# First attention of a decoder layer: queries and keys turned before they are split, scores in three wide passes, the causal mask added by a TensorE product

**Trace summary.** How to read it: one execution, slowest core, us unless ns; L and a number is a source line. 1 busy time by engine, 2 the same in 40 slices (tenths; PEclk the granted TensorE clock), 3 DMA queues, 4 the chain that set the end, 5 groups by cost and what they waited for, 6 DMA issues and landing times.

```text
span 782.3 us, 13562 instructions
## 1 busy us (share of the span) xinstructions
PE 756.1 (97%) x4809; PEld 646.6 (83%) x4809; DVE 535.1 (68%) x1019; ACT 289.5 (37%) x620; POOL 388.4 (50%) x377
## 2 busy tenths in 40 slices
PE   6799999999999999999999999999999999999996
PEld 4588888898888888888888888888888888888874
DVE  4889999986666665665656557556655655577777
ACT  4666666643232323322232233222322323233435
POOL 7766766783644534463444445354444624443203
PEclk9999999999999999999999999999999999999999
DMA  7800004022353222222332322233232222141002
GB/s 185 214 18 18 17 17 125 5 70 72 84 144 93 55 54 82 55 54 63 92 86 54 80 54 54 54 80 78 61 103 54 54 54 81 28 113 22 3 0 108
DMA packets 107875, 53.55 MB, mean 68 GB/s; under 512 B 80448, under 2 KB 96960, under 8 KB 107840
## 3 DMA queue, kind: packets, MB, share of 16 engines
q1 hardware_dynamic: 107008, 51.51, 25.6%
q10 hardware_dynamic: 576, 1.05, 0.4%
q0 software_dynamic: 256, 0.52, 0.3%
HBM read 32.62 MB, written 2.10 MB: 44 GB/s over the span
## 4 chain that ended last, share of the span: by engine, by line
PE 81%; DVE 9%; POOL 4%; issue 3%; DMA 1%; ACT 1%; SPq 0%; DVEq 0%; POOLq 0%
PE bank L761 23%; PE bank L697 22%; PE bank L507 13%; PE s_bank L773 7%; DVE arena_r L1660 3%; PE bank L531 2%; PE bank L745 2%; DVE small L1756 2%; PE bank L919 2%; PE bank L586 2%; POOL arena_f L1429 1%; PE s_bank L745 1%; POOL arena_f L1424 1%; DVE arena_f L1744 1%; DMA arena_f<-in_L_attn_Wo 1%
## 5 line engine op out<-in xcount | busy, mean ns | idle before, releaser
L761 PE MATMUL bank<-arena_r 128*128 128x512 f32 x768 | 192.0, 399 | 0.0
L697 PE MATMUL bank<-arena_r 128*128 128x512 f32 x720 | 185.3, 400 | 0.5 <-DVE arena_r L1660 0.5
L1028 ACT ACTIVATE arena_r<-bank 128x256 fp32r<-128x256 f32 (+2 forms) x217 | 96.1, 471 | 191.6 <-PE bank L728 105.7
L761 PEld LDWEIGHTS bank<-arena_r 128*128 128x128 f32 x768 | 139.7, 188 | 27.4
L697 PEld LDWEIGHTS bank<-arena_r 128*128 128x128 f32 x720 | 130.8, 188 | 29.6 <-DVE arena_r L1660 0.8
L507 PE MATMUL bank<-arena_r 128*128 128x256 f32 (+1 forms) x1056 | 147.4, 295 | 1.3 <-DVE arena_r L1660 0.6
L507 PEld LDWEIGHTS bank<-arena_r 128*128 128x128 f32 x1056 | 137.5, 191 | 9.2 <-DVE arena_r L1660 2.4
L1660 DVE TENSOR_TENSOR arena_r<-bank,arena_r 128x256 fp32r<-128x256 f32 (+2 forms) x185 | 88.8, 497 | 46.5 <-ACT arena_r L1028 45.4
L1501 POOL TENSOR_TENSOR arena_f<-arena_f 128x512 f32<-128x512 f32 x30 | 39.2, 1305 | 110.2 <-DVE arena_f L1849 110.2
L1898 DVE COPY_PREDICATED arena_f<-mask_i,small 128x512 f32<-128x512 int32 x32 | 41.6, 1301 | 52.2 <-ACT arena_f L1028 52.2
L1866 DVE TENSOR_TENSOR arena_f<-bank,arena_f 128x512 f32<-128x512 f32 x64 | 43.8, 685 | 42.6 <-PE bank L761 42.5
(11 more groups left out here) (160 smaller groups left out, 1112.0 us busy)
## 6 DMA issues: line engine op xcount, KB each, us to landing
arena_f<-arena_f SPq DMA_DIRECT2D x120, 128.0 KB, 2.5
arena_f<-in_L_xattn_Wo SPq DMA_DIRECT2D x8, 1024.0 KB, 5.6
arena_f<-in_L_xattn_Wq SPq DMA_DIRECT2D x14, 512.0 KB, 4.0
arena_f<-in_x SPq DMA_DIRECT2D x8, 256.0 KB, 3.0
arena_f<-in_x SPq DMA_DIRECT2D x1, 2048.0 KB, 10.4
arena_f<-in_L_xattn_Wk SPq DMA_DIRECT2D x8, 256.0 KB, 3.0
arena_f<-in_L_xattn_Wv SPq DMA_DIRECT2D x8, 256.0 KB, 3.3
arena_f<-in_ctx SPq DMA_DIRECT2D x8, 256.0 KB, 3.1
```

Source lines behind the costliest of these rows:

```text
L697: mm = pe.matmul(BQ2[f][:], w2q_s[a][:, e, j, f, :], xT[b][:, e, tok], start=(e == 0 and n == 0), stop=(e == EC - 1 and n == 2))
L761: mm = pe.matmul(BO2[i][:], at2[a][:, h, i * P:(i + 1) * P], w2o_s[b][:, h, :], start=(h == 0 and n == 0), stop=(h == HG - 1 and n == 2))
L1028: act.activation(dst, src, ACT.Copy).then_inc(done, 1)
```

**Old kernel.**

- median of the timed runs: 788.21 us
- the profiled execution: its time, its span: 784.15 us, 782.3 us
- TensorE (PE) busy: 756.1 us, 97% of the span
- VectorE (DVE) busy: 535.1 us, 68%
- GpSimd (POOL) busy: 388.4 us, 50%
- ScalarE (ACT) busy: 289.5 us, 37%
- chain that ended last: PE 81%, DVE 9%, POOL 4%
- granted clock of TensorE: 0.996 of full speed

**Computes.**

```python
xq = (x @ Wq).reshape(b, s, 32, 16); xk = (x @ Wk).reshape(b, s, 8, 16); xv = (x @ Wv).reshape(b, s, 8, 16)
xq = apply_rotary_emb(xq)
xk = apply_rotary_emb(xk)
xk = jnp.repeat(xk, 4, axis=2)
xv = jnp.repeat(xv, 4, axis=2)
scores = jnp.einsum('bqhd,bkhd->bhqk', xq, xk) / math.sqrt(16)
causal = jnp.tril(jnp.ones((s, s), dtype=bool))
scores = jnp.where(causal[None, None], scores, -jnp.inf)
probs = jax.nn.softmax(scores.astype(jnp.float32), axis=-1)
out = jnp.einsum('bhqk,bkhd->bqhd', probs, xv).reshape(b, s, 512)
return out @ Wo
...
x = _layernorm(x + attention(x, ...))
x = _layernorm(x + cross_attention(x, ctx, ...))   # 32 heads of width 128, 8 key heads
x = _layernorm(x + ffn(x, ...))
```

**Change tried.**

- Queries and keys are turned as they are (float32), and then split. The columns of Wq are put in another order when it is split, by number of the head within its group (`by_turn`), so that four transposes turn a tile's queries, one for each of the four heads of a group, with 8 groups x 16 in the rows.
- Keys are spread by GpSimd's sum into a zeroed tile such that its four turned blocks are block-diagonal in the groups: for each row half (four groups), four blocks of 64 keys, each with the 16 rows of its own group filled.
- A score unit is then three passes of 256 columns for each of the two batches, with 64 rows, in place of eight products of 64 columns.
- Ahead of them one product of 512 columns with 64 rows (`rows_q` by `bars`) writes 0 or -2^120 into each place of the unit, and the passes add to it. The predicated copy becomes a ScalarE copy.
- Order changes follow on all engines; the probabilities' buffers and the rows of Wo's product are indexed by head number.

The diff, cut to its core:

```diff
-NEG1 = -1e38
+BAR = -2.0 ** 120
...
+        spread = f1.take(4 * 144)
+        spread_k = cut(spread, i=4, x=144)[:, :, 0:P].rearrange("p i (g r) -> p i g r", g=2)[:, :, :, 0:D1]
...
-            def qk_stage(t, first):
-                pe.wait_ge(s_ql, t + 1)
-                if isinstance(t, int) and t == 1:
-                    pe.wait_ge(r_table, 1)
-                for j, (kind, n) in enumerate((("q", 0), ("q", 1), ("k", 0), ("q", 2), ("q", 3), ("k", 1))):
-                    if j == 2:
-                        pe.wait_ge(s_kl, t + 1)
-                    if j >= 3:
-                        pe.wait_ge(s_qke, 6 * t + j - 2)
-                    elif j > 0 and not first:
-                        pe.wait_ge(s_pl, 4 * t - 2 + j)
-                    for i in range(4):
-                        m = 4 * n + i
-                        src = f32(stack_q[:, 2 * m:2 * m + 2, :].rearrange("p h r -> p (h r)")) \
-                            if kind == "q" else f32(stack_k[:, m, :])
-                        mm = pe.transpose(QK[j % 3][:, i * P:(i + 1) * P], src, ident[:])
-                    mm.then_inc(s_qk, 1)
+            def q_turns(t):
+                pe.wait_ge(s_qs, t + 1)
+                if not is_first(t):
+                    pe.wait_ge(s_kl, t)
+                if isinstance(t, int) and t == 1:
+                    pe.wait_ge(r_table, 1)
+                for e in range(HG):
+                    mm = pe.transpose(TX[:, e * P:(e + 1) * P], t1q[:, e * P:(e + 1) * P], ident[:])
+                mm.then_inc(s_qt, 1)
+
+            def k_turns(t):
+                pe.wait_ge(s_ks, t + 1)
+                pe.wait_ge(s_ql, t + 1)
+                for i in range(4):
+                    mm = pe.transpose(TX[:, i * P:(i + 1) * P], spread[:, i * P:(i + 1) * P], ident[:])
+                mm.then_inc(s_kt, 1)
...
             def s_stage(t, units, first):
+
                 even, odd = units
-                pe.wait_ge(s_qke, 6 * t + 3 + 3 * (even // 2))
+                heads = slice(even, even + 2)
                 if even >= 2 or not first:
                     pe.wait_ge(s_cp, 4 * t + odd - 1)
-                for i in range(4):
-                    g = 4 * (even // 2) + i
-                    for b in range(2):
+                else:
+                    pe.wait_ge(s_bar, 2)
+                for u in units:
+                    rows = slice(S * (u % 2), S * (u % 2) + S)
+                    pe.matmul(SB[u % 2], rows_q[rows].rearrange("p j q -> p (j q)"),
+                              bars[rows].rearrange("p x k -> p (x k)"), start=True, stop=False,
+                              skip_group_check=True)
+                if even == 0:
+                    pe.wait_ge(s_ql, t + 1)
+                    pe.wait_ge(s_kl, t + 1)
+                for b in range(2):
+                    for n, (a, c) in enumerate(PASSES):
                         for u in units:
                             rows = slice(S * (u % 2), S * (u % 2) + S)
-                            mm = pe.matmul(SB[u % 2][:, (4 * b + i) * S:(4 * b + i + 1) * S],
-                                           qT1[rows, b, 2 * g:2 * g + 2, :].rearrange("p j q -> p (j q)"),
-                                           kT1[rows, g, b * S:(b + 1) * S], start=True, stop=True)
-                            if i == 3 and b == 1:
+                            mm = pe.matmul(SB[u % 2][:, 4 * S * b:4 * S * b + 4 * S],
+                                           qT1[a][rows, b, heads, :].rearrange("p e q -> p (e q)"),
+                                           kT1[c][rows, b, :, :].rearrange("p i k -> p (i k)"),
+                                           start=False, stop=(n == 2), skip_group_check=True)
+                            if b == 1 and n == 2:
                                 mm.then_inc(s_s, 1)
...
                 b_stage(i + 1, False)
-                s_stage(i, (2, 3), not old)
                 if oldest:
                     x1_stage(w, i)
+                s_stage(i, (2, 3), not old)
...
                     table_turn()
-                pt_stage(i, 0)
+                q_turns(i + 1)
...
                 kv_stage(i + 1, False)
-                pt_stage(i, 1)
+                pt_stage(i, 0)
                 if ahead:
                     pe.wait_ge(s_rq, i + 2)
                     a_stage(i + 2)
+                pt_stage(i, 1)
+                k_turns(i + 1)
                 if old:
                     wo_stage(v, i, not oldest)
                 pt_stage(i, 2)
                 pt_stage(i, 3)
-                qk_stage(i + 1, False)
...
+            def scores_copy1(v, u, first):
+                act.wait_ge(s_s, 4 * v + u + 1)
+                if u >= 2 or not first:
+                    act.wait_ge(s_sub, 4 * v + u - 1)
+                copy(sc1[u % 2], banks[5 + u % 2][:], s_cp)
...
-            def key_low(t):
-                pool.wait_ge(s_kh, t + 1)
-                sk = stack_k.rearrange("p g (a b d) -> p g a b d", a=4, b=2)
-                pool.tensor_tensor(sk[:, :, :, 1], bcast(t1k.rearrange("p (g d) -> p g d", g=G1), 2, 4),
-                                   f32(sk[:, :, :, 0]), ALU.subtract).then_inc(s_kl, 1)
...
-            def masked(v, u, first):
-                dve.wait_ge(s_s, 4 * v + u + 1)
-                if u >= 2 or not first:
-                    dve.wait_ge(s_sub, 4 * v + u - 1)
-                sc = cut(sc1[u % 2], b=8, k=S)
-                hold()
-                dve.copy_predicated(sc, bcast(causal[:], 1, 8), cut(banks[5 + u % 2][:], b=8, k=S)).then_inc(s_cp, 1)
...
+            def causal_bars():
+
+                dve.wait_ge(d_ident, 16)
+                dve.tensor_tensor(rows_q, bcast(ident[:, 0:S], 1, 2), bcast(ident[:, S:P], 1, 2),
+                                  ALU.add).then_inc(s_bar, 1)
+                dve.tensor_scalar(bars, bcast(causal[:], 1, 8), -BAR, BAR, ALU.mult, ALU.add).then_inc(s_bar, 1)
```

More of the change, by code:

```diff
@@ L98, in decoder_layer @@
         xt = [cut(v, c=EC, n=P) for v in parts(r1, EC * P)]
[L99 to L102, removed]
+        rows_q = cut(r1.take(P), j=2, q=S)
+        bars = cut(r1.take(512), x=8, k=S)
+        r1.take(4 * 608)
+        qT1 = [cut(v, b=2, e=HG, q=S) for v in parts(r1, HG * P)]
+        kT1 = [cut(v, b=2, i=4, k=S) for v in parts(r1, 4 * P)]
+        r1.take(1024)
         vpad = [cut(v, b=2, n=640) for v in parts(r1, 2 * 640)]
@@ L211, in decoder_layer @@
         s_vr, s_vh, s_vl = sem("s_vr"), sem("s_vh"), sem("s_vl")
-        s_qk, s_qke = sem("s_qk"), sem("s_qke")
+        s_qt, s_kt, s_bar = sem("s_qt"), sem("s_kt"), sem("s_bar")
         s_s, s_cp, s_mx, s_sub = sem("s_s"), sem("s_cp"), sem("s_mx"), sem("s_sub")
@@ L250, in decoder_layer, with by_group, by_turn @@
         PASSES = ((0, 0), (0, 1), (1, 0))
+        def by_group(w, c):
+            return w[:, c, 0:E].rearrange("p (g e d) -> p g e d", g=G1, e=HG)
+        def by_turn(w, c):
+            return w[:, c, 0:E].rearrange("p (e g d) -> p g e d", e=HG, g=G1)
         def is_unit(u):
@@ L361, in stage_v @@
                                      [:, :, D1 * h:D1 * h + D1]).then_inc(d_v, 16)
-            sp.wait_ge(s_dinit, 6)
+            sp.wait_ge(s_dinit, 4)
             stage_v(0, True)
@@ L541, in pt_stage @@
             def pt_stage(v, u):
-                if u < 2:
-                    pe.wait_ge(s_qke, 6 * v + 5 + u)
-                else:
+                if u >= 2 or not is_first(v):
                     pe.wait_ge(s_pl, 4 * v + u - 1)
@@ L557, in pv_stage @@
                         pe.wait_ge(s_res, v)
-                pe.wait_ge(s_pl, 4 * v + 2 * half_ + 2)
+                pe.wait_ge(s_pl, 4 * v + 3 + half_)
                 for j in range(2 * half_, 2 * half_ + 2):
@@ L623, in table_turn @@
                 pe.wait_ge(d_cs, 16 * T)
-                pe.wait_ge(s_qke, 6)
+                pe.wait_ge(s_kl, 1)
                 for n in range(2):
@@ L635, in first_steps @@
                 a_stage(1)
-                qk_stage(0, True)
+                q_turns(0)
+                k_turns(0)
             def tile_steps(i):
@@ L1039, in _ @@
                 act.wait_ge(d_w1q[c], 16)
-                copy(w1[0][:, c, 0:E], w1_raw[:, c, 0:E], s_w1h)
+                copy(by_turn(w1[0], c), by_group(w1_raw, c), s_w1h)
             act.wait_ge(d_w1kv, 32)
@@ L1055, in p_high @@
                     act.wait_ge(s_pv, v)
-                copy(pT1[0][:, :, 2 * (u // 2):2 * (u // 2) + 2, u % 2, :],
+                copy(pT1[0][:, :, 2 * (u % 2):2 * (u % 2) + 2, u // 2, :],
                      banks[3 + u % 2][:].rearrange("p (b j n) -> p b j n", b=2, j=2), s_ph)
@@ L1067, in expo, with q_high @@
                 act.activation(p1[u], p1[u], ACT.Exp, scale=SCALE1).then_inc(s_ex, 1)
-            def first_high(t):
-                act.wait_ge(s_qs, t + 1)
+            def q_high(t):
+                act.wait_ge(s_qt, t + 1)
                 if not is_first(t):
-                    act.wait_ge(s_qk, 6 * t)
```

(137 more changed lines are left out.)

3 lines of the change are left out of this document (1 added, 2 removed).

**Forecast.** The prediction took TensorE to bound the first attention. Savings of 2.1 + 0.4 - 0.3 = 2.2 us a tile, seven times, 15.5 us, plus about 2 us from the first tile, gave 771 us, range 764 to 779.

**After the run.** The edit saved 2.8% of the run time.

The changed kernel takes 766.13 us (median of four runs, 764.84 to 766.81) against 788.27 us for the kernel before in the same comparison: a ratio of 0.9723, 95% interval 0.9696 to 0.9751. The profiled execution took 764.84 us, with a span of 763.0 us, 19.3 us less than before. The medians lie 22.1 us apart: when profiled, the kernel before took 4.1 us less than its median (784.15 us), the changed kernel 1.3 us less. Both profiled executions had 0.996, so the 19.3 us are compared at one clock.

The account below looks back on a forecast made before the run.

Parts of the forecast that it names:

- That TensorE bounds the first attention: First attention, a middle tile's step of 18.94 us: TensorE, busy 18.49 us, sets its length, and no other engine takes over afterwards.
- Sixteen fewer transposes save 2.1 us a tile: TensorE's transposes of the stacks, cut from 24 to 8 a tile at 0.133 us each: 2.1 us saved a tile.
- The wait at the seam of 0.4 us goes: Between tiles, the transposes waited for VectorE's low parts; that wait of 0.4 us a tile should go.
- Scores cost 0.3 us more a tile: TensorE's scores: a pair of units goes from 1.01 to 1.15 us, or 0.3 us more a tile.
- the strongest way to a slower kernel: Row halves don't overlap, a pair takes 2.0 us, scores' way sets 19.6 us steps: about 793 us; slower by over 0.5%: 0.04.
- GpSimd's chain stays just under TensorE's step: The chain through GpSimd's ten operations a tile, estimated at some 15 to 16 us, stays just under TensorE's step.
- Seven times 2.2 us, and 2 us from the first tile: First attention's tiles: 2.2 us saved seven times, 15.5 us, and about 2 us more from the first tile's shorter chain.
- The wait for the gathered rope rows: First tile: a wait for these rows eats part of the about 2 us gained there; no separate size given.
- All that follows just starts earlier: After the first attention's tiles: what follows is TensorE's work and starts earlier by as much as was gained before it.
- The sum: Whole kernel: 2.1 + 0.4 - 0.3 = 2.2 us a tile, seven times, 15.5 us, plus about 2 us, giving 771 us.

**Why the prediction was right in time, and which steps missed.**

**Main cause.** The measured gain is 22.1 us between medians and 19.3 us between the two profiled executions; six middle steps, each 2.66 us shorter, are 16.0 us of it. Before the change a middle tile's step of 18.94 us was a loop through two engines: TensorE made the query projection; VectorE then worked in order for 11.7 us, two predicated copies of scores of 0.67 us each among it, before it had the queries' low part; TensorE then made 24 transposes in 3.2 us and the scores before the next projection. The change cuts the transposes to 8, done inside the step and off the seam, and takes all four predicated copies, 3.0 us, off VectorE. The step then is TensorE's work alone, 16.29 us. With the 16 transposes put back into the changed kernel it was 17.96 us (776.8 us in all), with the predicated copies put back in place of the mask's product 17.92 us (776.0 us), with both 18.74 us (780.5 us), against 766.1 us: each half alone would have brought some 0.8 us a step, the two together 2.45.

**That TensorE bounds the first attention.** Half right, and the step that missed. It holds after the change: more transposes were paid for in full, at 0.11 us each. Before it, TensorE's 18.49 us of busy time was close to the step, but VectorE's 17.76 us of ordered work stood as a second floor and the chain ran through both. The prediction foresaw that VectorE would keep some 15 us (15.01 measured) and so not take over, but it gave the removal of the predicated copies no share of the sum: the whole gain was priced as TensorE's work and its wait. In those terms the 2.66 us a step do add up, 2.22 us less busy time of TensorE and 0.4 us of wait, but only because VectorE was relieved in the same change. With the copies left on VectorE the changed kernel's step is 17.92 us and the kernel 10 us slower.

**Sixteen fewer transposes save 2.1 us a tile.** Right mechanism, sized too low: 2.47 us. The price of 0.133 us each was taken from 3.20 us for 24, where they didn't run back to back; the eight that remain cost 0.09 us each (0.73 us). Sixteen more of them, put back where the eight stand, cost only 1.67 us a step (0.10 us each).

**The wait at the seam of 0.4 us goes.** Right: it is gone, and that stretch is 0.58 us shorter.

**Scores cost 0.3 us more a tile.** Right: 0.28 us. A pair of units takes 1.14 us against 1.15 forecast, though by luck so exactly: the mask's products take 0.34 us, not 0.25, and the six pairs behind them 0.80, not 0.90. The two row halves overlap: their products start within 0.01 us of each other, and a pair of 256 columns takes 0.12 us. By that the strongest way to a slower kernel, 2.0 us a pair, didn't come about. The Trainium skill says in TensorEngine Tiling (Array Packing), section Key Properties, that different tiles of the array can load weights and multiply in parallel; this trace agrees, with 0.12 us for two products of 64 rows.

**GpSimd's chain stays just under TensorE's step.** It did: GpSimd is busy 11.1 us in the step and TensorE waits for nobody. Without the mask's product (a kernel that leaves the causal mask out) the step fell to 15.92 us, so the way through GpSimd was no longer than that. With the mask on VectorE the chain went through GpSimd's subtraction and scaling, so it wasn't far.

**Seven times 2.2 us, and 2 us from the first tile.** The seven steps gave 18.1 us for the 15.5 forecast, 16.0 of it in the six from the second tile's scores to the eighth's. The first tile's term was mis-sized too: the second query projection starts at 19.5 us instead of 23.2, which is 3.7 us, not 2. The wait for the gathered rope rows, which was to eat part of it, isn't there: TensorE waited 1.05 us for them before the change and not at all after.

**All that follows just starts earlier.** Missed, by 2.5 us. From the last tile's scores to the end the changed kernel is slower, 630.84 us against 628.36. TensorE's timeline of the changed kernel shows where:

```profile
134.18 3.10 PE L572 MATMUL bank<-arena_r 128*128 128x256 f32 x24 [0.81 <-DVE arena_r L1670]
...
145.49 0.63 PE L558 MATMUL s_bank<-ident,arena_f 128*128 128x128 f32 x4 [0.35 <-POOL arena_f L1442]
...
151.56 0.63 PE L558 MATMUL s_bank<-ident,arena_f 128*128 128x128 f32 x4 [1.27 <-POOL arena_f L1442]
```

In the last tile no work of a next tile fills TensorE while the scores go round through the softmax, so it waits 0.81 us for low parts of the seventh tile's probabilities, which VectorE now makes last in its step, and 0.35 and 1.27 us for GpSimd's scaling. Before the change only the last of these places had such a wait, 0.42 us. That is 2.0 us more of waits, and the last tile's two pairs of units cost 0.3. From about 172 us of the changed kernel on both run alike: the second attention's first wide projection starts at 171.71 against 191.00, 19.3 us earlier, and that difference stays to the end.

**The sum.** The terms added up to 17.5 us of gain, and in the two profiled executions they come to 19.3: 2.6 us more from the seven steps, 1.7 more from the first tile, 2.5 less from what follows. That the sum came within 2 us of it is in part luck, as the misses went both ways. The other 2.8 us up to the medians' 22.1 are no term of the sum; they are the difference of the 4.1 and 1.3 us by which the two profiled executions lie below their medians.

**What stays open.** With the transposes tripled and the predicated copies put back the kernel takes 780.5 us, still 0.7% less than before. Those 5 us belong to the rest of the change (the order of calls, the keys' low part off GpSimd, the smaller splits), to the first tile and to the clock, whose mean was 0.994 to 0.999 in this kernel's runs against 0.988 to 0.996 in those of the kernel before; no run separates them.

**What to carry to other kernels.**

When the busiest engine shows 98% and the next one 94% of a step, follow the chain through one step before pricing a change: it may be a loop in which both pay, and then a relief of either alone is worth far less than both together (here 0.8 us a step each, 2.45 both). Work moved off one engine onto a less loaded one belongs in the account even when that engine isn't the busiest: the gain on the busiest may not come without it. Price the instructions that remain by a stretch where they run back to back, and price the last turn of a pipeline by itself, since nothing fills its waits.

**What the runs showed of the hardware.**

TensorE's clock dropped in the first tile, before and after. Busy times and granted clock of the kernel before, then of the changed one:

```profile
17.40:22.30 4.90, 4.48 (x26) 3.91 (x26) 2.74 (x6) 4.48 (x9) 4.13 (x4) 0.65 0.41 80
```

```profile
19.50:23.84 4.34, 4.34 (x14) 3.21 (x12) 2.48 (x5) 1.91 (x4) 2.34 (x3) 0.66 0.66 133
```

```profile
19.52 4.39 PE L543 MATMUL bank<-arena_r 128*128 128x512 f32 x12
```

A granted clock of 0.65 is a mixture of the lower level, 1.2 GHz or half, and the full 2.4 GHz. Before the change TensorE had stood idle for 3.72 us just ahead of that stretch; in the changed kernel it had worked with gaps of 0.56, 1.50 and 1.1 us. The twelve products of the query projection took 4.39 us there, where the same twelve take 3.02 us at full clock, so 1.4 us of the changed kernel's first tile is the lower clock's. The Trainium skill says in TensorE: Matmul & The Clock Gate, Part 1, that the throttled state is the default and activity releases it; both traces agree, with 0.65 and 0.66 behind the gaps and 1.00 in every later step.

With each of the eight transposes made three times over, TensorE had the same three gaps (0.55, 1.50 and 1.1 us), but more work between them, and its clock stayed at 1.00 through the first tile; its four runs show a mean clock of 0.997 to 0.999, the changed kernel's 0.993 to 0.996. Without the mask's product (the kernel that leaves the causal mask out) it fell a second time, to 0.72 between 36.8 and 42.0 us, behind waits of 1.25 and 1.92 us; the changed kernel waited 1.24 and 1.93 us at these places and kept 1.00. With the predicated copies put back it fell a second time too, to 0.77 between 37.4 and 42.0 us.

With the transposes tripled, a float32 transpose of 128 x 128 costs 0.11 us from start to start in a run of twelve, although each one's own record lasts 0.27 us; counted by records, eight would have been priced at more than twice what they take.
